# Scan by matmuls with eight products a batch instead of ten, and a carry computed on VectorE

### Which function is being tuned?

```
x = x + layernorm(x) * r          # r_t = 0.9 * r_(t-1) + ctx_t * ctx_t
x = x + quant_linear(relu(quant_linear(layernorm(x), w1, b1)), w2, b2)
# quant_linear: activations by one scale max(x)/255 over the whole tensor,
#               weights by a scale per output channel, max|w|/127
```

### What does the change do?

VectorE adds 0.9^128 times the squares of tile 0 to the squares of tile 1, into a buffer `carried` (two of them, in turn). This sum stands for both tiles at the distances 1 (for tile 2) and 2 (for tile 3). So tile 2 needs two products and tile 3 three, eight a batch, and `decay_mat` holds three blocks instead of four. VectorE makes the sum of batch 0 after the statistics of x of batch 0, and that of batch j + 1 in batch j after product 2, y_stats 1 and x_stats 2. TensorE waits for it before the scan of tile 2.

```
-        decay_mat = work[:, 2 * ROW:2 * ROW + 4 * P]
+        carried = [work[:, 3 * ROW + ROW // 2 + n * D:3 * ROW + ROW // 2 + (n + 1) * D] for n in range(2)]
+        decay_mat = work[:, 2 * ROW:2 * ROW + 3 * P]
...
-        decays, impulse = xt[XS - 1][:, 0, 0:4 * P], xt[XS - 1][:, 1, 0:4 * P]
+        decays, impulse = xt[XS - 1][:, 0, 0:3 * P], xt[XS - 1][:, 1, 0:3 * P]
...
+            def carry(j):
+                dve.wait_ge(ctx_squared, j + 1)
+                wait_count(dve, scan_ready, (j - 1) * NI)
+                dve.scalar_tensor_tensor(carried[j % 2], ct[j % CS][:, 0, :], DECAY ** P, ct[j % CS][:, 1, :],
+                                         ALU.mult, ALU.add).then_inc(carry_ready, 1)
...
             for j in range(3):
                 for i in range(NI):
                     x_stats(j, i)
+                if j == 0:
+                    carry(0)
...
                     product(j, i)
                     y_stats(j, i - 1)
                     x_stats(j + 3, i)
+                    if i == 2 and j + 1 < NB:
+                        carry(j + 1)
...
-                terms = [(k, kv[:, i - k, :]) for k in range(i + 1)]
+                terms = [(0, kv[:, i, :])]
+                if i > 0:
+                    terms.append((1, carried[j % 2] if i == 2 else kv[:, i - 1, :]))
+                if i == 3:
+                    terms.append((2, carried[j % 2]))
+                if i == 2:
+                    pe.wait_ge(carry_ready, j + 1)
```

More of the change, by code:

```diff
@@ L189, in build @@
         w_ints = [arena[:, 7 * ROW + n * (ROW // 2):7 * ROW + (n + 1) * (ROW // 2)].bitcast(F16) for n in range(2)]
-        carried = [work[:, 3 * ROW + ROW // 2 + n * 2 * D:3 * ROW + ROW // 2 + (n + 1) * 2 * D].rearrange("p (i d) -> p i d", i=2)
-                   for n in range(2)]
-        decay_mat = work[:, 2 * ROW:2 * ROW + 4 * P]
+        carried = [work[:, 3 * ROW + ROW // 2 + n * D:3 * ROW + ROW // 2 + (n + 1) * D] for n in range(2)]
+        decay_mat = work[:, 2 * ROW:2 * ROW + 3 * P]
         diag_cs, diag_bq = ot[:, 0, :], ot[:, 1, :]
-        decays, impulse = xt[XS - 1][:, 0, 0:4 * P], xt[XS - 1][:, 1, 0:4 * P]
+        decays, impulse = xt[XS - 1][:, 0, 0:3 * P], xt[XS - 1][:, 1, 0:3 * P]
         ps = es.enter_context(nc.psum_tensor("ps", [P, 8, BANK], F32))
@@ L394, in _ @@
             gp.wait_ge(gp_step, 1)
-            for m, w in ((impulse, 4 * P), (ident[:, :], P), (ident_b[:, :], P)):
+            for m, w in ((impulse, 3 * P), (ident[:, :], P), (ident_b[:, :], P)):
                 last = gp.affine_select(out=m, in_=m, compare_op=ALU.not_equal, fill=1.0, base=0,
```

### What did one profiled run look like?

One profiled execution on the slowest core, in us unless ns is written; L12 is line 12 of the kernel. 1 busy time (PEld: TensorE's weight loads), 2 busy tenths in 40 slices (PEclk: granted clock), 3 DMA queues, 4 the chain that ended last, 5 costly groups with the idle time before them and its releaser, 6 DMA issues. The chain is left out here.

```text
span 1274.8 us, 15533 instructions
## 1 busy us (share of the span) xinstructions
PE 1216.2 (95%) x5386; PEld 561.0 (44%) x5386; DVE 871.2 (68%) x1262; ACT 980.4 (77%) x1211; POOL 162.3 (13%) x394
## 2 busy tenths in 40 slices
PE   5998999998799999999999999799999999999998
PEld 2444444443344444444444444344444444434343
DVE  4887999886577777777777777564565554444456
ACT  4788899886677777777777776788788777777794
POOL 2655546544000000000000000000000000000000
PEclk9999999999799999999999999899999999999999
DMA  9999999971377899999999988599999999999996
GB/s 354 404 399 342 391 350 342 355 260 66 159 303 286 312 414 401 366 362 354 352 355 364 358 334 353 204 365 418 416 417 416 417 416 417 417 418 415 417 363 232
DMA packets 134614, 448.78 MB, mean 352 GB/s; under 512 B 10740, under 2 KB 10760, under 8 KB 123400
## 3 DMA queue, kind: packets, MB, share of 16 engines
q1 hardware_dynamic: 82312, 273.71, 54.7%
q10 hardware_dynamic: 52224, 174.08, 37.0%
HBM read 254.81 MB, written 192.94 MB: 351 GB/s over the span
## 5 line engine op out<-in xcount | busy, mean ns | idle before, releaser
L866 PE MATMUL ps<-w2T,xq 128*128 128x512 f16 x2048 | 449.2, 380 | 12.7 <-ACT xq L586 12.3
L824 PE MATMUL ps<-xq,w1T 128*128 128x512 f16 x2048 | 448.6, 380 | 1.4 <-DVE xq L701 1.4
L586 ACT ACTIVATE xq<-xq,hb,hs 128x512 f16<-128x512 f32 x494 | 357.5, 801 | 83.1 <-PE ps L866 70.7
L692 DVE TENSOR_REDUCE work<-xq 128x2 f32<-128x1024 f32 x255 | 311.1, 1220 | 125.7 <-ACT xq L535 125.7
L535 ACT ACTIVATE xq<-ps 128x1024 f32<-128x1024 f32 x255 | 260.9, 1023 | 123.1 <-PE ps L824 122.8
L866 PEld LDWEIGHTS ps<-w2T,xq 128*128 128x128 f16 x2048 | 198.9, 98 | 263.0 <-ACT xq L586 27.4
L802 PE MATMUL ps<-xq,work 128*128 128x512 f32 x640 | 283.0, 603 | 24.8 <-ACT xq L469 24.8
L824 PEld LDWEIGHTS ps<-xq,w1T 128*128 128x128 f16 x2048 | 199.3, 98 | 236.7 <-issue 1.8
L802 PEld LDWEIGHTS ps<-xq,work 128*128 128x128 f32 x640 | 122.7, 193 | 178.2 <-issue 161.2
L740 DVE TENSOR_TENSOR work<-ps,cs_bc 128x512 f32<-128x512 f32 x128 | 86.9, 690 | 89.4 <-PE ps L866 82.9
L751 DVE SCALAR_TENSOR_TENSOR work<-work,nmean,bq_bc 128x512 f32<-128x512 f32 x96 | 65.7, 747 | 82.5 <-DMA work<-x_scratch 82.4
(11 more groups left out here) (99 smaller groups left out, 455.2 us busy)
## 6 DMA issues: line engine op xcount, KB each, us to landing
hidden_scratch<-xq SPq DMA_DIRECT2D x240, 512.0 KB, 6.0
xq<-hidden_scratch ACTq DMA_DIRECT2D x220, 512.0 KB, 19.8
xq<-in_ctx_dram ACTq DMA_DIRECT2D x31, 1024.0 KB, 9.5
xq<-in_x_dram SPq DMA_DIRECT2D x24, 1024.0 KB, 11.9
x_scratch<-xq SPq DMA_DIRECT2D x24, 1024.0 KB, 8.3
out_dram<-work SPq DMA_DIRECT2D x24, 1024.0 KB, 14.8
work<-x_scratch SPq DMA_DIRECT2D x22, 1024.0 KB, 8.0
work<-x_scratch ACTq DMA_DIRECT2D x21, 1024.0 KB, 8.3
```

What stands on the lines that cost most here:

```text
L586: act.activation(hq[c % HQ], src[:, c % 2, :], ACT.Relu, bias=hb[:, q:q + 1], scale=hs[:, q:q + 1]).then_inc(h_scaled, 1)
L692: dve.tensor_reduce(hmax[:, b * NF + 2 * q:b * NF + 2 * q + 2], src, AX.X, ALU.max).then_inc(kept_maxed, 1)
L824: last = pe.matmul(bank, w1T[:, k, f * P:(f + 1) * P], xq_rows(b, k), start=(k == 0), stop=(k == KD - 1))
L866: last = pe.matmul(acc_bank(s, i), src[:, i * P:(i + 1) * P], w2T[:, q, :], start=first, stop=final)
```

### How long did it take before?

| | |
|---|---|
| median of 3 runs | 1276.0 us (1275.71 to 1276.96) |
| profiled execution | 1276.56 us |
| its span (first to last instruction) | 1274.8 us |
| mean granted TensorE clock | 0.988 of full speed |
| TensorE busy | 1216.2 us (95%) |
| ScalarE busy | 980.4 us (77%) |
| VectorE busy | 871.2 us (68%) |
| HBM traffic | 448.78 MB, 352 GB/s over the span |

### What was predicted before the run?

VectorE bounds the start, a GpSimd, ScalarE and VectorE ring the weight pairs, TensorE only the late stretch. Terms -6.6 + 2.2 + 8 = 3.6 us gained: 1272.4 us on the median's level, range 1266.5 to 1281 (forecast's own 1269 to 1276).

### Did it help?

The kernel needs nearly the same time, 0.17% less.

Over 20 runs each the kernel before takes 1277.06 us and the changed one 1275.15 us (1271.76 to 1277.28): a ratio of 0.9983, 95% interval [0.9976, 0.9990], a gain of 1.9 us. The forecast was a gain of 3.6 us. The time did fall, and it lies in the range that was given, but the fall is 0.17%: the prediction counted a change as faster only from 0.2% on (2.6 us), so by its own line this is no change, to which it had given 0.30, and not the faster that had 0.50. The profiled execution took 1275.38 us (span 1273.6). Of the terms behind the 3.6 one came out nearly as forecast, three were mis-sized, and a loss of 1.4 us was not in the sum at all.

What follows compares the result with a forecast made beforehand.

Steps and rivals of the forecast that it cites:

- What bounds each stretch: Scan stage: VectorE limits the start, a ring of GpSimd, ScalarE and VectorE the weight pairs, TensorE only the late stretch.
- The start, 3c: Start, to about 49 us: carries 1, 2 and 3 in VectorE's gapless work cost c = 0.66 us each (0.60 to 0.69).
- The pairs, c in each of seven: Weight pairs, 49 to 191 us: the even batch's carry costs c, 0.66 us, in each of 7 periods.
- The prediction's own sign of being wrong: Scan stage: wrong if the pairs lengthen by more than c (0.66 us), or the late stretch does not speed up.
- the ring: Weight pairs: GpSimd's rounding and statistics, ScalarE's factors and VectorE's work wait for each other, 20.89 to 19.57 us a period.
- The carry of the odd batch is covered: Weight pairs: the odd batch's carry falls in VectorE's 1.12 us wait before 184.48 and costs nothing.
- TensorE's wait for the carry: Scan stage, tile 2: TensorE's wait for the sum is covered, by about 3 us in the late stretch.
- Rival 2: Weight pairs: TensorE's clock falls after longer gaps; two losses a pair, 3.4 us, give 1284.7 us; chance 0.17.
- The late stretch: Batches 18 to 28: 8.1 us a batch, the middle of 7.87 and 8.32; gain 2.2 us.
- rival 1: Batches 18 to 28: the transfers hold the pace, 8.32 us a batch as before, 1274.6 us; chance 0.24.
- The last batches: From 287.21 us to the scan stage's end: 22.1 us instead of 30.6, gain taken as 8, lower end 5.2.
- What the scan stage gains, the span gains: Whole kernel: both products behind the scan stage are the same work, so its gain or loss passes to the span.

Runs made afterwards that it cites:

- E2: The changed kernel without the carry instruction or its wait, eight matmuls kept, tile 1's squares in place of the sum: 1260.67 us, ratio 0.9872.
- E7: The changed kernel with a one-input statistics instruction of the same 0.60 us in the carry's place, waits kept: 1272.47 us in a single execution.
- E9: Changed kernel, even batches' carry ahead of tile 2's product, odd batches' between two statistics, but in batches 3, 5, 7, 9 at the batch's end: 1266.45 us.
- E1: The kernel before with the carry and TensorE's wait for it added, all ten matmuls kept, the carry's sum not used: 1290.23 us, ratio 1.0093.
- E8: The changed kernel run again, unaltered: 1275.07 us, ratio 0.9986.

### Why was the prediction right, and where it was not?

*What bounds each stretch* stood. The pairs did not follow TensorE's work (E2: 3.4 us of it gone from each, and they took the same time), the late stretch did.

*The start, 3c*: predicted 2.0, measured 1.89. Carry(0) fell into VectorE's wait for x, as said, and the carry's step is 0.60 us, the lower end of my 0.60 to 0.69. I had taken the nearest operation's mean in four (0.685) nearly whole; the step from start to start of VectorE's other 512-wide instructions was the better row.

*The pairs, c in each of seven*: the step that failed. Predicted 7 x 0.66 = 4.6, measured 6.00: 7 x 0.60 = 4.2, and 0.45 in each of the first four. The prediction's own sign of being wrong, pairs that lengthen by more than c, is met in those four (1.04). I had followed the ring through GpSimd as a wait (0.59 us for the row statistics) and costed the carry on VectorE alone. "The carry of the odd batch is covered" was true of VectorE's time and false of GpSimd's: beside that carry runs GpSimd's part of the same ring. The warning was in the trace before the change, in the 0.72-us step shown above.

*TensorE's wait for the carry*: covered, as said, in the pairs and in the late stretch, though it was far longer in the pairs than I thought. In the last batch it is not covered: TensorE waits 0.37 us for the carry up to 307.19, and ScalarE then waits for TensorE. In the pairs TensorE waits up to 4.5 us for the carry and then runs slowly. TensorE's timeline of the changed kernel, two records that take 1.10 us at full clock:

```profile
185.86 2.05 PE L817 MATMUL ps<-xq,work 128*128 128x512 f32 x2 [4.52 <-DVE work L606]
```

Rival 2 had the right place and the right mechanism (clock 0.89 from 140 to 200 us) and the wrong cover: E7 and three of E9's first pairs, with the same kind of waits, show the loss hidden whole, and E1 shows it deciding when the two matmuls are not saved.

*The late stretch*: I took 8.1 us a batch, between VectorE's 7.87 and the old 8.32; it was 7.83, VectorE without a gap. The gain was 4.87 and not 2.2. The transfers did not hold the pace, so rival 1 falls. The next limit is not far off, but it is ScalarE: in E7, E8 and E9 the same batches took 7.91 to 8.00, with one or two waits of VectorE for ScalarE of up to 0.83 us, and ScalarE itself stands still for nothing just before them (in E7 from 215.06 to 229 us, with the copy of a weight quarter, L495, 1.93 us, between its factors).

*The last batches*: predicted 8, measured 6.35. I followed TensorE, ScalarE and VectorE step by step and left out GpSimd, for which ScalarE waits 1.17 us ahead of batch 30's factors. Three of GpSimd's nine steps there are long beside products (0.53, 0.65 and 0.53 us instead of 0.20), 1.1 us together. ScalarE's timeline of the changed kernel:

```profile
299.37 0.72 ACT L475 ACTIVATE work<-work,nmean 128x512 f32<-128x512 f32 x1 [1.17 <-POOL cs_bc L428]
```

*The sum*: -7.89 + 4.87 + 6.35 = 3.3 at the scan stage's end, against 3.6. That the two agree is luck: 1.3 too little loss forecast in the start and the pairs, 2.7 too little gain in the late stretch, and the 1.65 too much that was forecast at the end nearly cancel. The upper end of the forecast's own range is also summed wrongly: -6.9 + 0 + 5.2 is a loss of 1.7, 1277.7 us and not 1276. The measured time lies below either.

*"What the scan stage gains, the span gains"* is the premise that cost the rest: in the two executions compared, 1.4 of the 3.3 us went at the start of the first product, where the granted clock rose no sooner though the work began sooner. Over the two profiles of each kernel the scan stage ends 2.9 us sooner and the second product starts 1.6 sooner. Whether another execution would lose as much there is not shown (E7).

### What carries over to other kernels?

An instruction that is free on its own engine can still stand in another engine's way: before adding a two-input instruction to VectorE, look at what GpSimd does at that moment, and whether a ring waits for it. Place the new work where both are off the path, and count the place as part of the change; here the place was worth 9 us (1275 to 1266), the change itself 2. When a stage ends sooner, read TensorE's clock at the start of the next one before handing on the whole gain.

### What did the runs show of the hardware that was not expected?

- GpSimd steps of 0.20 us on 128x8 elements take 0.5 to 0.78 us when they fall due beside a 0.6-us VectorE instruction with two SBUF inputs, and 0.20 beside one with one input (E7). A GpSimd power of 1.64 us that had begun 0.54 us before the carry was not held, and did not hold it (E9).
- The holding goes the other way as well: beside GpSimd's rounding of a whole quarter (171.87, 2.39 us) a product of VectorE takes 1.84 us instead of 0.69 (172.95, kernel before).
- After two waits of 2.80 us, 14 scan matmul records took 9.30 and 7.94 us, and 6.25 after a 0.60-us wait (E1).
- The first 16 matmuls of the same first product took 4.96 to 6.58 us in twelve profiles; the clock was 0.50 as they began.
